# A gated cross-attention and MLP kernel: shared output banks, paired transposes, fp32r MLP weights and first keys without DMAs

**Profiler page.** One profiled execution on the slowest core, in us unless ns is written; L12 is line 12 of the kernel. 1 busy time (PEld: TensorE's weight loads), 2 busy tenths in 40 slices (PEclk: granted clock), 3 DMA queues, 4 the chain that ended last, 5 costly groups with the idle time before them and its releaser, 6 DMA issues. The chain is left out here.

```text
span 287.7 us, 5392 instructions
## 1 busy us (share of the span) xinstructions
PE 251.9 (88%) x1876; PEld 214.8 (75%) x1876; DVE 220.6 (77%) x568; ACT 129.8 (45%) x271; POOL 124.5 (43%) x151
## 2 busy tenths in 40 slices
PE   2355797977999899999789999898999999999995
PEld 1134585755867768887488788678999999999995
DVE  4772779987778878889898999988597497955950
ACT  3349365684563465774177445441242233202410
POOL 7710004089520210210210009884178878854893
PEclk9995579997999999999889999999999999999999
DMA  6759903100020012320010020100211111120120
GB/s 176 237 84 155 198 2 122 78 2 0 0 58 0 1 57 55 149 55 3 0 52 5 0 77 18 41 17 2 74 22 55 39 41 43 32 76 1 39 91 18
DMA packets 13054, 15.65 MB, mean 54 GB/s; under 512 B 2498, under 2 KB 12388, under 8 KB 12644
## 3 DMA queue, kind: packets, MB, share of 16 engines
q1 hardware_dynamic: 12080, 14.92, 20.2%
q10 hardware_dynamic: 948, 0.40, 0.5%
HBM read 10.63 MB, written 0.56 MB: 39 GB/s over the span
## 5 line engine op out<-in xcount | busy, mean ns | idle before, releaser
L568 POOL TENSOR_TENSOR e_h<-e_h,v_rest 128x256 f32<-128x256 f32 (+4 forms) x95 | 79.8, 840 | 28.0 <-DVE e_h L941 16.2
L832 DVE TENSOR_REDUCE mx<-ps 128x2 f32<-128x308 f32 x128 | 55.7, 470 | 12.7 <-PE ps L962 12.4
L656 ACT ACTIVATE ex<-ps 128x512 f32<-128x512 f32 x80 | 45.1, 600 | 16.3 <-PE ps L962 15.1
L962 PE MATMUL ps<-qk_hi,w_hi 128*128 128x256 f32 x176 | 51.0, 290 | 1.0 <-DVE e_sg L928 1.0
L962 PE MATMUL ps<-k_st,q_st 128*128 128x308 f32 x128 | 43.5, 395 | 6.7 <-DVE mx L832 3.3
L962 PE MATMUL ps<-qk_lo,w_hi 128*128 128x256 f32 x176 | 49.1, 279 | 0.0
L962 PE MATMUL ps<-qk_hi,w_lo 128*128 128x256 f32 x176 | 49.1, 279 | 0.0
L731 ACT ACTIVATE e_sg<-ps 128x512 f32<-128x512 f32 x44 | 26.4, 600 | 49.5 <-PE ps L962 49.2
L962 PE MATMUL ps<-e_down,e_h 128*128 128x128 f32 x352 | 42.7, 276 | 0.7 <-POOL e_h L568 0.6
L962 PEld LDWEIGHTS ps<-e_down,e_h 128*128 128x128 f32 x352 | 40.8, 192 | 1.1 <-POOL e_h L568 0.8
L520 POOL TENSOR_SCALAR rstd<-mv 128x2 f32<-128x2 f32 x16 | 3.5, 219 | 83.2 <-DVE mv L800 82.5
(11 more groups left out here) (105 smaller groups left out, 370.2 us busy)
## 6 DMA issues: line engine op xcount, KB each, us to landing
v_rest<-comb_rows SPq DMA_DIRECT2D x32, 128.0 KB, 3.0
w_raw<-in_experts SPq DMA_DIRECT2D x2, 1408.0 KB, 7.6
q_st<-qk_hi SPq DMA_DIRECT2D x16, 128.0 KB, 3.9
e_down<-in_experts SPq DMA_DIRECT2D x1, 1408.0 KB, 6.0
q_st<-qk_lo SPq DMA_DIRECT2D x8, 128.0 KB, 4.3
q_st<-q_st SPq DMA_DIRECT2D x6, 160.0 KB, 4.6
w_raw<-in_f_int SPq DMA_DIRECT2D x1, 576.0 KB, 6.4
x<-in_x SPq DMA_DIRECT2D x4, 128.0 KB, 3.5
```

The lines of the kernel that those rows point to most:

```text
L568: ins = nc.gpsimd.tensor_tensor(h, h, row.unsqueeze(1).broadcast_to([end - first, j - i, HT]), ALU.mult)
L656: nc.scalar.activation(ex[:, u % 2, t, :], ps[:, E_BANK[n % 2], :], ACT.Exp).then_inc(e_read, 1)
L832: nc.vector.tensor_reduce(mx[:, u % 2, k // 2, 2 * (k % 2):2 * (k % 2) + 2], ps[:, A_BANK[n % 2], 0:2 * S].rearrange("p (h s) -> p h s", h=2),
L962: return nc.tensor.matmul(o, lhsT, rhs, start=start, stop=stop, skip_group_check=True)
```

**Timings so far.**

| | us |
|---|---|
| time, median of 3 (lowest, highest) | 290.13 (289.65, 290.52) |
| time of the profiled execution | 289.47 |
| its span in the profile | 287.7 |
| busy: TensorE, VectorE, ScalarE, GpSimd | 251.9, 220.6, 129.8, 124.5 |
| 0 to 40 us: TensorE, VectorE, granted clock | 22.53, 23.85, 0.79 |
| 40 to 200 us: TensorE, VectorE, granted clock | 145.50, 138.16, 0.98 |
| 200 to 288 us: TensorE, VectorE, granted clock | 83.85, 58.57, 1.00 |

**Reference program.**

```python
def xattn(x, y):        # layer 0: followed by relu MLP 128 -> 256 -> 128; layer 1: clip, then Wo
    q, k, v = heads(x @ Wq + bq), heads(y @ Wk + bk), heads(y @ Wv + bv)
    attn = softmax(einsum('bhqd,bhkd->bhqk', q, k) * 8 ** -0.5)
    return einsum('bhqk,bkhd->bqhd', attn, v)

def ffn0(x):            # hidden 384, int weights times 1/127
    return (silu(x @ (w_gate / 127).T) * (x @ (w_up / 127).T)) @ (w_down / 127).T

def ffn1(x):            # 8 experts, hidden 344
    w, idx = top_k(x @ Ws + bs, 2); combine = scatter(softmax(w), idx)
    return sum_e combine[e] * ((silu(x @ Wg[e]) * (x @ Wu[e])) @ Wd[e])

x = x + tanh(g_xattn[0]) * (relu(xattn0(layernorm(x), ctx) @ W1 + b1) @ W2 + b2)
x = x + tanh(g_ffn[0]) * ffn0(layernorm(x))
x = x + tanh(g_xattn[1]) * (xattn1(layernorm(x), ctx) @ Wo + bo)
x = x + tanh(g_ffn[1]) * ffn1(layernorm(x))
```

**Change tried.**

- The outputs of the two quarters of heads of a unit are added into the same 256 columns of the bank, the second quarter 16 rows lower in each strip; one copy of 256 columns and two transposes follow in place of 512 columns and four. The rows of W1 and Wo are reordered to match.
- The maxima of both quarters of a unit are transposed together: two transposes of 16 columns in place of four of 8. Both quarters receive all rows, and the mask of the keys picks the ones that count.
- The MLP with integer weights takes its gate and up weights as whole numbers in fp32r; its input is split in two fp32r parts, and the scale moves to the tanh and the down weights. A product in float32 becomes two in fp32r.
- The subtraction of the experts' weight splits and the addition of the output bias move from GpSimd to VectorE.
- The first layer's keys, and the queries of the first 256 tokens, are formed three times by TensorE, directly in the three strips, and copied from PSUM, with no DMA.
- The lists of steps of all engines are ordered anew.

```diff
 KB = 160
 KST = G * S + G * 32
...
     "tensor": """
-        load.0 keys.0 keys.1 turn.0.0.0 query.0.0.0 turn.0.0.1 turn.0.1.0 query.0.0.1 query.0.1.0 turn.0.1.1
-        query.0.1.1 values_in.0 scan.0.0 scan.0.1 values_in.1 scan.0.2 scan.0.3 scan.0.4 scan.0.5 scan.0.6
...
+        key_rows.0 load.0 keys.1 turn.0.0.0 key_rows.1 key_rows.2 turn.0.0.1 query_rows.0 query_rows.1 scan.0.0
+        query.0.0.1 scan.0.1 key_rows.3 turn.0.1.1 scan.0.2 scan.0.3 scan.0.4 query_rows.2 turn.0.1.0
+        query_rows.3 scan.0.5 scan.0.6 scan.0.7 query.0.1.1 scan.1.0 scan.1.1 query.0.1.0 values_in.0 scan.1.2
+        scan.1.3 shift.0 scan.1.4 exps.0.0 exps.0.1 exps.0.2 rests.0 scan.1.5 exps.0.3 scan.1.6 exps.0.4
...
-    g_users = {"keys": 1, "values_in": 1, "query": 1, "mlp_up": 1, "mlp_down": 1, "ffn_up": 1, "ffn_down": 1,
+    g_users = {"key_rows": 1, "query_rows": 1, "keys": 1, "values_in": 1, "query": 1, "mlp_up": 1, "mlp_down": 1, "ffn_up": 1, "ffn_down": 1,
...
-    last_turns = [step for step in STEPS if step[0] == "turn" and step[1] == 3]
+    split_turns = [step for step in STEPS if step[0] == "turn" and step[1] in (1, 3)]
...
-        v_main = sb("v_main", [128, 2, B, H, DH + 1])
+
+        v_pair = sb("v_pair", [128, 2, B, H // 2, PAIR_W])
...
-        pv = sb("pv", [128, 2, T])
+        pv = sb("pv", [128, 2, HT])
...
-        head_mask = sb("head_mask", [128, G])
+        head_mask = sb("head_mask", [128, 2, G])
...
+        bq_rows = sb("bq_rows", [96, J])
...
-        f_w = sb("f_w", [128, 3, FH])
+        f_up = sb("f_up", [128, 2, FH], F32R)
+        f_down = sb("f_down", [128, FH])
...
+        def wait_ffn_ups(eng, b, h):
+
+            for f in range(3):
+                wait_g_full(eng, g_turn[("ffn_up", b, h, f)])
...
-        def wait_keys(eng, l):
+        def wait_keys(eng, l, j):
             eng.wait_ge(ld_mask, 16)
-            eng.wait_ge(k_in[l], 16 * 3)
+            if l:
+                eng.wait_ge(k_in[l], 16 * 3)
+            else:
+                wait_g_read(eng, g_turn[("key_rows", j)])
             eng.wait_ge(rows_one[l], 1)
+
+        def own_rows(b, h, l):
+
+            return (l, b, h) == (0, 0, 0)
...
-                if step[0] == "bias":
-
-                    _, i, b, h = step
-                    pool.wait_ge(*before)
-                    pool.wait_ge(xn_done, QH * (normed_no[("normed", i, b, h)] + 1))
-                    pool.wait_ge(bias_scaled, 1)
-                    xb = x[:, b * QT + QH * h:b * QT + QH * (h + 1), :]
-                    nc.gpsimd.tensor_tensor(xb, xb, bias_out[:, i // 2:i // 2 + 1, :].broadcast_to([128, QH, D]),
-                                            ALU.add).then_inc(biased, 1)
-                    before = (biased, bias_no[step] + 1)
...
-                if step[0] == "split":
-                    n = step[1]
-                    w, cols = n % 2, slice(n // 2 * CHUNK, (n // 2 + 1) * CHUNK)
-                    pool.wait_ge(*before)
-                    pool.wait_ge(split_hi, n + 1)
-                    nc.gpsimd.tensor_tensor(w_lo[w][:, cols], w_raw[w][:, cols],
-                                            w_hi[w][:, cols].bitcast(F32), ALU.subtract).then_inc(split_lo, 1)
-                    before = (split_lo, n + 1)
...
+                elif kind == "key_rows":
+                    j = step[1]
+                    turn = g_turn[step]
+                    wait_g_full(act, turn)
+                    nc.scalar.copy(k_rows[0][0:96, j, :].bitcast(F32R), g_bank(turn)[0:96, 0:KW]).then_inc(key_hi, 1)
+                elif kind == "query_rows":
+                    j = step[1]
+                    turn = g_turn[step]
+                    wait_g_full(act, turn)
+                    act.wait_ge(q_scaled, 1)
+                    nc.scalar.activation(q_st[0][0:96, 0, j, 0:HT], g_bank(turn)[0:96, 0:HT], ACT.Identity,
+                                         bias=bq_rows[:, j:j + 1]).then_inc(query_hi, 1)
...
                     _, l, j = step
-                    wait_keys(act, l)
+                    wait_keys(act, l, j)
                     keys = k_rows[l][:, j, :].rearrange("p (b c) -> p b c", b=B)
                     for first, to, width in STACK:
                         for g in range(G):
                             last = nc.scalar.activation(
                                 k_st[l][:, j, :, to + g * width:to + (g + 1) * width],
-                                keys[:, :, first:first + width], ACT.Identity, scale=head_mask[:, g:g + 1])
+                                keys[:, :, first:first + width], ACT.Identity, scale=head_mask[:, j % 2, g:g + 1])
                     last.then_inc(k_ready[l], 1)
...
-                    nc.scalar.copy(v_main[:, :, b, :, 0:DH],
-                                   bank[:, 0:2 * D].rearrange("p (l h d) -> p l h d", l=2, h=H))
+                    heads = bank[:, 0:2 * D].rearrange("p (l q i g d) -> p l q i g d", l=2, q=2, i=2, g=G)
+                    for l in range(2):
+                        for i in range(2):
+                            nc.scalar.copy(v_pair[:, l, b, :, V_AT[i]:V_AT[i] + DH].rearrange("p (q g) d -> p q g d", g=G),
+                                           heads[:, l, :, i, :, :])
                     for g in range(G):
                         rows = slice(32 * g, 32 * g + 32)
                         parts = bank[rows, 2 * D:4 * D].rearrange("p (l j f) -> p l j f", l=2, j=J)
-                        last = nc.scalar.copy(v_rest[rows, :, b, :, 32 * g:32 * g + DH],
-                                              parts[:, :, :, DH * g:DH * (g + 1)])
+                        for i in range(2):
+                            to = 32 * g + ODD * i
+                            last = nc.scalar.copy(v_rest[rows, :, b, i::2, to:to + DH],
+                                                  parts[:, :, i::2, DH * g:DH * (g + 1)])
...
                     wait_g_full(act, turn)
                     if l:
-                        act.wait_ge(q_in[b][h], 16 * 3)
+                        wait_ffn_ups(act, b, h)
...
                     u = step[1]
                     act.wait_ge(tr_full, tr_turn[step] + 1)
                     l, b, h, p = UNITS[u]
-                    nc.scalar.copy(
-                        q_st[l][96:96 + 2 * G, b, 2 * p:2 * p + 2, HT * h:HT * (h + 1)]
-                        .rearrange("r j (q t) -> r q j t", q=QH),
-                        tr[0:2 * G, :].rearrange("r (q j t) -> r q j t", q=QH, j=2)).then_inc(tr_read, 1)
+
+                    nc.scalar.copy(q_st[l][96:96 + 4 * G, b, 2 * p:2 * p + 2, HT * h:HT * (h + 1)],
+                                   tr[0:4 * G, 0:HT].unsqueeze(1).broadcast_to([4 * G, 2, HT])).then_inc(tr_read, 1)
...
-                    nc.scalar.copy(pv[:, u % 2, :], ps[:, PV_BANK, :]).then_inc(pv_read, 1)
...
                     _, i, b, h = step
                     act.wait_ge(tr_full, tr_turn[step] + 1)
                     tokens = slice(HT * h, HT * (h + 1))
-                    if i < 3:
+                    if i in (0, 2):
                         nc.scalar.copy(xt[:, b, tokens], tr[:, 0:HT]).then_inc(tr_read, 1)
                     else:
 
-                        nc.scalar.copy(xt[:, b, tokens], tr[:, 0:HT])
-                        act.wait_ge(q_in[B + b][h], 16 * 3)
+                        if i == 3:
+                            nc.scalar.copy(xt[:, b, tokens], tr[:, 0:HT])
+                        if not own_rows(b, h, i // 2):
+                            act.wait_ge(q_in[i // 2 * B + b][h], 16 * 3)
                         nc.scalar.copy(qk_hi[:, b, tokens].bitcast(F32R), tr[:, 0:HT]).then_inc(x_hi_done, 1)
                 elif kind == "mlp_up":
...
+                    nc.scalar.activation(sg[:, ups % 2, :], g_bank(turn)[:, 0:HT], ACT.Tanh, scale=DEQ / 2)\
                         .then_inc(ffn_tanh, 1)
                     ups += 1
...
                     l = step[1]
                     turn = g_turn[step]
-                    dve.wait_ge(k_hi_done, l + 1)
+                    dve.wait_ge(k_hi_done, l)
                     nc.vector.tensor_tensor(k_lo[l].bitcast(F32R), g_bank(turn)[:, 0:KW], k_hi[l],
                                             ALU.subtract).then_inc(g_read[turn % 2], 1)
+                elif kind == "key_rows":
+
+                    j = step[1]
+                    turn = g_turn[step]
+                    dve.wait_ge(key_hi, j + 1)
+                    rows = k_rows[0][64:96, j, :]
+                    nc.vector.tensor_tensor(rows.bitcast(F32R), g_bank(turn)[64:96, 0:KW], rows, ALU.subtract)\
+                        .then_inc(g_read[turn % 2], 1)
+                elif kind == "query_rows":
+
+                    j = step[1]
+                    turn = g_turn[step]
+                    dve.wait_ge(query_hi, j + 1)
+                    rows = q_st[0][32:64, 0, j, 0:HT]
+                    nc.vector.scalar_tensor_tensor(rows, g_bank(turn)[32:64, 0:HT], bq_rows[32:64, j:j + 1],
```

(131 more changed lines are left out.)

178 lines of the change are left out of this document (103 added, 75 removed).

**Predicted.** It took TensorE's wait for the first score product, a middle with TensorE and VectorE both busy, and a TensorE-bound expert stretch: 290 - 8 (start) - 6 (middle) = 276 us, range 268 to 285 us eight times in ten.

**After the run.** Change in run time: -3.5%.

The kernel after takes 279.77 us (median of 4 runs, 278.81 to 280.3) against 289.89 us for the kernel before, measured beside it, a ratio of 0.9647 (95% interval 0.9613 to 0.9682): 10.1 us faster.

A forecast was written before the change was run, and what follows sets the result against it.

The forecast's parts named there:

- The early start: Before the first scan: direct PSUM copies start it near 14 us instead of 25.68; 8 us counted as kept.
- My strongest rival: Scans: VectorE's extra 12 us hold TensorE, early start lost to later queries, lower clock; about 294 us; slower given 0.07.
- The TensorE terms: Middle, 40 to 200 us: fp32r MLP products save 6 us over 12 steps, halved transposes 6 us over 32.
- VectorE's 12 us: Middle: eight splits, eight bias additions and four new residual passes add 12 us of work to VectorE.
- the step that charged VectorE's 12 us with half of TensorE's 12: Middle: 12 us saved on TensorE against 12 us more on VectorE, counted as 6 us net gain.

**Why the prediction was right in sum and wrong in its parts.**

**The main cause.** Of the 10.1 us, 6.0 are TensorE time: with the MLP products in float32 and the transposes made twice, the new kernel took 285.79 us against 279.77. The other 4 us come from the new order together with the moves from GpSimd to VectorE (the halved output copies of ScalarE are in them too and were not tried apart). Order and moves are also what lets TensorE's savings through. With splits and bias additions back on GpSimd the new kernel took 289.36 us, with all savings in place, and the kernel before with only its lists in the new order took 290.21: there the savings are worth about 1 us or less. None of the parts gave a gain by itself: the TensorE savings in the old order took 291.32 us, the new order alone 290.21, the splits moved alone 292.19, savings and moved splits in the old order 296.24, against 290 before.

**Why it takes all.** The middle is a chain of scans in which TensorE, VectorE and ScalarE wait for each other. Where GpSimd works beside them, certain VectorE instructions end only when its instruction does: a 0.35 us conversion took 1.82 us beside a split, two normalizations of 0.6 us took 3.54 us. In the new kernel with the splits put back on GpSimd, TensorE then idles some 2 us, and the stretch behind shows a lower granted clock (0.76 from 45 to 52 us, 0.91 from 45 to 100). By the 64th of the 128 row maxima of the scans this kernel is 8 us behind the new one (104.7 against 96.9 us); how much of that is the hold and how much the clock was not separated. Behind it the lag hardly grew until the experts.

These 8 us are not the price that the kernel before paid. Its splits are on GpSimd as well, and hold two normalizations and a split of the maxima for 4.4 us between 63 and 68 us, but its lists put other steps there, and what the holds cost it was not measured apart: moving its splits alone made it slower.

In such a chain TensorE's saved time only turns into waits: with the savings in the old order TensorE was 8 us less busy in the middle and every step came when it did before.

The Trainium skill, page "SBUF — State Buffer", section "Who interferes with whom", says that VectorE and GpSimd share a pair of SBUF ports, that where a VectorE instruction in a two-port mode (`tensor_scalar` can enter one) meets GpSimd, whichever issued first has the pair for its whole instruction, that VectorE operations with two inputs in SBUF contend with GpSimd instructions that read SBUF, and that `tensor_reduce` never does. The traces agree: the blocked ones are a `tensor_scalar` (1.82 us for 0.35), the key stacks with two inputs (3.38 us for 1.91) and normalizations, which are `tensor_scalar` too (3.54 us for 0.6), while row maxima, a `tensor_reduce` that reads PSUM, kept their length when issued during a split (two in 0.83 us). That page's rule, applied ahead, would have told that the moves spare VectorE these holds, though not how much they cost.

**The early start: the step that failed.** I put the first scan at 14 us in place of 25.68 and counted 8 us of that as kept. It came 8 us sooner (17.64 us), and was worth nothing: with the first keys and queries spread by DMAs again the new kernel took 279.84 us. The lead is gone by the second unit: the 16th row maximum, its last, ends at 41.3 us, 40.5 with the DMA start and 37.5 in the kernel before. VectorE's list puts more ahead of it, 19.80 us of work from 15 to 41 us against 15.54, three layer-1 key stacks at 1.9 us each among it, and ScalarE waits for VectorE to set the ones of the values ahead of the first unit's shift. My strongest rival had the lead lost as well, but to the next queries' DMAs; no wait of TensorE from 17 to 46 us in the new kernel names a DMA. The chain of waits of the new kernel there (start, us, what):

```profile
31.03 0.96 DVE v_pair L809
32.86 0.26 DVE v_rest L817 x2
33.20 0.57 ACT v_pair L644 x4
33.89 0.26 ACT v_rest L651 x2
...
34.71 0.58 ACT q_st L671
35.34 0.81 PE ps L1025 x2
```

VectorE's filling of the value tiles, ScalarE's copies of the values, its shift copy, and then the first of the second score products at 35.34 us, when in the kernel before it was at 35.11. Whether another place of these steps would keep the lead was not tried.

**The TensorE terms.** Their sum was right, 12 us forecast and some 11.5 put back by the two undone savings, but by two misses that cancel. An MLP step saves 0.38 us and not 0.5 (0.86 us in float32, 0.48 in fp32r): the 1.99 us that I read for two steps run to the end of the last product, which overlaps with what follows. A set of transposes saves 0.21 to 0.23 us and not 0.18 (0.35 or 0.36 us to 0.14 or 0.13). Of the 11.5 us, 6 are seen in the time.

**VectorE's 12 us.** Also right in size: 6.9 us of splits, 3.3 of bias additions, 1.6 of residual passes. But VectorE's busy time rose only by 4.8 us (220.6 to 225.4), since instructions that GpSimd used to hold, or that stood behind a held one, became shorter. By form, the kernel before and then the kernel after (busy us, mean ns of one | idle before):

```profile
L809 DVE TENSOR_SCALAR xn<-x,mv,rstd 128x128 f32<-128x128 f32 x32 | 17.6, 595 | 4.9 <-POOL rstd L521 4.9
...
L846 DVE TENSOR_TENSOR mx_parts<-mx,mx_parts 128x16 fp32r<-128x16 f32 x16 | 5.6, 351 | 0.5
```

```profile
L856 DVE TENSOR_SCALAR xn<-x,mv,rstd 128x128 f32<-128x128 f32 x32 | 14.4, 598 | 1.9 <-POOL rstd L544 1.7
...
L894 DVE TENSOR_TENSOR mx_parts<-mx,mx_parts 128x16 fp32r<-128x16 f32 x16 | 3.2, 201 | 0.5
```

The normalizations lost 3.2 us, the maxima's second split 2.4. So the step that charged VectorE's 12 us with half of TensorE's 12 was wrong: the move was charged in full and nothing was credited for what GpSimd no longer blocks.

**The sum.** The gain behind the start was forecast as 12 us of TensorE less 6 for VectorE, with no term for the new order. The runs give 6 us for the TensorE savings and, in place of 6 less, 4 more for order and moves together, about 10 where 6 were forecast. The two errors, 8 us too many at the start and 4 too few behind it, left the sum 4 us off. That the time fell into the range of 268 to 285 us is in part luck, as two errors of opposite sign kept it there.

**What stays open.** The 4 us need both order and moves, as the new order alone gave no clear gain and the splits' move without the order none; with both, and the old TensorE work, it is 285.79 us. But the positions of the moved steps in the kernels of the experiments were mine, not tuned, and the bias additions were not moved apart from the splits. The clock has a share that was not separated: over the middle 160 us it was 0.98 in the kernel before and 1.00 after, at most some 3 us of TensorE time by an estimate from these two numbers.

**What to carry to other kernels.**

A saving on the engine that the profile shows busiest counts only if the chain around it does not wait elsewhere: put the saved work back into the new kernel and also try the saving alone in the old one, since here the two answers were 6 us and no gain at all. Before pricing a move between VectorE and GpSimd by its instruction times, look for VectorE instructions that are long only while GpSimd runs; they are part of the price of leaving the work there. A lead at the first step of a pipeline is worth what is left of it a few steps later, so match steps of two traces rather than their starts.

**What the runs showed of the hardware that was not expected.**

A GpSimd clearing that only writes held VectorE's normalizations as well: 2.71 us for two of them in the new kernel, which is still there.

```profile
77.34 3.51 POOL L559 MEMSET q_st<- 32x4096 uint32 x1
...
78.30 2.71 DVE L856 TENSOR_SCALAR xn<-x,mv,rstd 128x128 f32<-128x128 f32 x2
...
81.08 0.41 PE L1075 MATMUL ps<-ident,xn 128*128 128x128 f32 x2 [1.12 <-DVE xn L856]
```

And the clock in the rows of the start is not to be taken as it stands. The stretch from 15 to 41 us, in the new kernel and in the one with GpSimd splits, whose work there is the same:

```profile
15.00:41.00 26.00, 18.05 (x65) 10.65 (x65) 19.80 (x54) 16.23 (x52) 1.12 (x1) 0.67 0.26 72
```

```profile
15.00:41.00 26.00, 19.84 (x64) 12.06 (x64) 19.70 (x54) 16.27 (x52) 1.21 (x1) 1.00 0.26 72
```

The second row gives a clock of 1.00, but the products there are the slower ones. The same two products at the same place, in the new kernel and in the other:

```profile
27.80 0.70 PE L1025 MATMUL ps<-xt,wq 128*128 128x256 f32 x2
```

```profile
28.10 1.22 PE L1029 MATMUL ps<-xt,wq 128*128 128x256 f32 x2
```

In the new kernel such a pair takes 1.05 us at 18.03 us, where its clock is 0.53 (16 to 26 us), and 0.70 where it is 1.00 (27 to 33 us). In the kernel with GpSimd splits products have the long form until 40 us, so TensorE ran at the lower of its two levels, 1.2 GHz, all that time, whatever the row says. The kernel before shows the same: 1.00 in its row for the first 20 us, and 1.19 us for such a pair at 8.84 us. Farther on, rows and products agree (0.76 with 1.91 us for 1.03). What can be said is that the new kernel had the higher level for a part of this stretch and the other kernel had not, and the 16th row maximum ended at 41.3 and 41.4 us all the same: there TensorE is not what the chain waits for.
